# Mixing matmuls in two halves, and work moved among VectorE, GpSimd and ScalarE, in a one-block vision tower

## The chip, the cores and the metric

One Trainium2 chip, 8 cores, each with 4 of the 32 images (256 tokens) and no exchange between cores. The time is the device time of the slowest core in microseconds (us), as the median of several executions. A profile is one execution; its times count from the start of that core's span.

## The reference, cut to what matters

```
# token mixer: per image and feature h, a sum over n of complex numbers, at 1024 times t
h = 2*real(sum_n C[:,h,n] * (A[h,n]-1)/log A[h,n] * A[h,n]**t)        # (32, 64, 1024)
# attention on layernorm(h): 32 heads of 32, causal, rotary
h = h + attention(layernorm(h), wq, wk, wv, wo)
# feed-forward: the weight is looked up from 4 bits of qweight in lut4 (or 8 bits where a norm is over 64)
h = h + (layernorm(h) @ dequant(qweight, lut4).T + bias)
```

## The kernel before, in words

Every core holds its residual stream transposed: `resid` is 128 partitions x 8 groups x 256 tokens, in fp32. Features lie on partitions, tokens are the columns. All five engines have a program written out by hand; they meet through counting semaphores (`S[...]`), and every engine works through its own list in order. The order of the lists is therefore the order of the work.

**Mix.** The token mixer is one matrix product per position h (64 of them): a table of powers (64 columns, the stationary operand) by an input of 64 columns (16 powers x 4 images), in two accumulating fp32 matmuls, with `w1` and with `w2`. GpSimd (`table_first`, `input_second`) and VectorE (`table_cross`, `input_first`, `table_sum`) prepare the operands in eight parts of 8 positions (`MIX_PARTS`). TensorE runs the parts in order. ScalarE takes each part out of PSUM in `take_mix(c)`: the 64 output rows hold both halves b of the features, and two copies put them on partitions 0-63 and 64-127 of `resid`. Then it squares a chunk of two parts.

Between these ScalarE builds the diagonals of `coef`, sixteen in all (`diagonal(o)`): the tables `DIAGONALS_AT` (in the mix), `DIAGONALS_LN1` (beside the first layer norm) and `DIAGONALS_BETWEEN` (beside the products) say where each stands. Codebook step 0 needs all sixteen.

**First layer norm.** It is done for two pairs g of chunks. Sums come from TensorE, `mean(g)` and `variance(g)` are VectorE's, the square root ScalarE's. GpSimd subtracts the mean in four parts (`centre(g)`), VectorE multiplies each part by the deviation (`normalise(g, part)`), ScalarE rounds it to fp16 (`x_high`) and VectorE makes the rest (`x_low`), so that a value is held as two fp16 numbers.

**Weights.** 32 pieces of 512 KB come in order on the SP queue. ScalarE rounds a piece to fp16 (`piece_high`); then either VectorE makes the low part from the unscaled piece (a piece in `DVE_PIECES`), or ScalarE makes a second pass that scales the piece in place (`piece_scaled`) and GpSimd subtracts. `w_hi` counts the pieces in order.

**Products and codebook.** Twelve products of 24 matmuls (`product(n)`; three per k, for the high and low parts) follow; 2 and 3 need pieces 4 to 7, each at its k. In between, 64 codebook steps turn the bit planes into feed-forward weights: TensorE multiplies `coef` by one-hot masks (`codebook_step`), ScalarE copies one half out (`codebook_copy`), VectorE selects the other by the top bit (`codebook_select`), and a step reuses the PSUM bank of the step four before it. VectorE builds the masks of 8 steps in `one_hot(j)`, ahead of the select of the step at which d % 8 == `HOT_LEAD`. The first, `one_hot(0)`, follows `match_first`, `match_plane(1)` and `match_plane(2)`. Steps 0 to 2 stand in product 3, steps 3 to 9 in product 4. VectorE's list there:

```
rotate(0); match_first(); piece 4; match_plane(1)
n=2: rotate(1); qk_low(0); match_plane(2); one_hot(0)
n=3: rotate(2); qk_low(1); selects 0..2
n=4: rotate(3); qk_low(2); selects 3..9, one_hot(1) ahead of 4
```

ScalarE's list behind the layer norm: `scale_product(0)`, then for n = 0, 1, ...: `qk_high`, the diagonals of `DIAGONALS_BETWEEN[n]`, the pieces of `PIECES_AT[n]` (6; 7, 8; 9, 10; 11, 12; 13, 14; ...) with the codebook copies spread between their passes. GpSimd's list there is pieces 6, 7, 8 and so on, with the zeroing of `v_bd` and a reordering of x from product 3 on.

The functions that the change touches, and their callers:

Of the kernel before, what the change touches and what calls it, by code (L numbers as in the profile page):

```python
# [27 lines left out]
J = L // P  # L28
# [17 lines left out]
TOP = TOP_ROWS * TOP_ROW  # L46
HOTS, MASKS = 4, 4

HOT_LEAD = 4

HOT_BEHIND_PRODUCTS = 5

# [35 lines left out]

SCALE_1_AHEAD_OF = 8

DVE_PIECES = (1, 4, 21, 22, 25, 28)
POOL_PIECES = [m for m in range(PIECES) if m not in DVE_PIECES]

STEPS_AT = {3: 3, 4: 7, 5: 8, 6: 8, 7: 9, "out0": 10, "out1": 13, "ffn": 6}
# [13 lines left out]

LAST_QK_AT = 4

DIAGONALS_AT = (range(0), range(0), range(0, 1), range(1, 2), range(2, 3), range(3, 4), range(4, 5), range(0))

DIAGONALS_LN1 = ((range(5, 9), range(9, 10)), (range(10, 11), range(0)))

DIAGONALS_BETWEEN = {0: range(11, 13), 1: range(13, 14), 2: range(14, 16)}

ORDER_X_AT = (3, 4, 5, 6)

# [55 lines left out]
def build(nc, a, out):  # L174
    ctx = ExitStack()
    with ctx:
# [3 lines left out]
        def carver(region, words):  # L180
# [127 lines left out]

            "w1_ready w2_ready first_ready cross_ready table_ready mixed mix_copied squared "

            "presums_ready presum_squares mean_pe sum_pe mean1_ready ln1_step var_ready rstd_ready centred xn_ready "
            "x_hi x_lo x_ordered "

            "prod_pe scaled rotated qk_pe qk_hi qk_lo v_zero v_hi v_lo "
# [170 lines left out]
        def _(pe):  # L485
# [6 lines left out]
            def mix(part):  # L492
                c, first, stop = MIX_PARTS[part]
                for ready in ("table_ready", "w1_ready", "w2_ready"):
                    pe.wait_ge(S[ready], part + 1)
                if c >= 2 and first == 0:
                    pe.wait_ge(S["mix_copied"], c - 1)
                for h in range(first, stop):
                    o = MIX[c % 2][h // 8][0:HW, h % 8 * 64:(h % 8 + 1) * 64]
                    tab = table[:, c, h].rearrange("p a b -> p (a b)")  # L500
                    nc.tensor.matmul(o, tab, w1[:, c, h].rearrange("p r i -> p (r i)"), start=True, stop=False)  # L501
                    last = nc.tensor.matmul(o, tab, w2[c][:, h].rearrange("p r i -> p (r i)"), start=False, stop=True)
                    if h % 8 == 7:
                        last.then_inc(S["mixed"], 1)

# [249 lines left out]
        def _(act):  # L755
# [79 lines left out]
            def take_mix(c):  # L835

                for half in range(2):
                    for o in DIAGONALS_AT[2 * c + half]:
                        diagonal(o)
                    act.wait_ge(S["mixed"], 2 * c + half + 1)  # L840
                    src = MIX[c % 2][half][0:HW, :].rearrange("p (h b x) -> p b x h", b=2, x=J * IMAGES)
                    for b in range(2):
                        last = A_(resid_chunk(c)[b * HW:(b + 1) * HW, :, half * 8:half * 8 + 8], src[:, b], ACT.Copy)
                last.then_inc(S["mix_copied"], 1)
                act.wait_ge(S["mix_copied"], c + 1)
                A_(square[:, c // 2, :, :, c % 2 * HC:(c % 2 + 1) * HC].rearrange("p j i h -> p (j i) h"), resid_chunk(c),
                   ACT.Square).then_inc(S["squared"], 1)
# [187 lines left out]
        def _(dve):  # L1035
# [126 lines left out]
            def codebook_select(d):  # L1162

                e, (j, blk) = d // 4, part_of(d)
                if d % 4 == 0 and E_ORDER[e] % 2 == 0:
                    if j >= MASKS:
                        dve.wait_ge(S["dq_done"], 8 * (j - MASKS + 1))
                    V.tensor_scalar(top_mask[:, j % MASKS], top_words[:, :, 0:TOP_ROW], BYTES << j if j < 7 else (BYTES << j) - (1 << 32), None,
                                    ALU.bitwise_and).then_inc(S["top_ready"], 1)
                if d % 8 == HOT_LEAD and 8 <= d + 8 < STEPS + HOT_LEAD and d // 8 + 1 != HOT_BEHIND_PRODUCTS:  # L1170
                    one_hot(d // 8 + 1)
                dve.wait_ge(S["dq_copied"], d + 1)
                dve.wait_ge(S["top_ready"], j + 1)
                V.copy_predicated(wf[:, :, j, blk * P:(blk + 1) * P],  # L1174
                                  top_bytes[:, j % MASKS, blk * P:(blk + 1) * P].unsqueeze(1).broadcast_to([P, 2, P]),
                                  dq_upper(d)).then_inc(S["dq_done"], 1)
# [13 lines left out]
            def variance(g):  # L1190
# [2 lines left out]
                ln1.link(V.scalar_tensor_tensor(var[:, g], LN1[1][g], EPS, var[:, g], ALU.add, ALU.subtract))  # L1193
                V.reciprocal(var[:, g], var[:, g]).then_inc(S["var_ready"], 1)

            def normalise(g, part):
                dve.wait_ge(S["rstd_ready"], g + 1)
                dve.wait_ge(S["centred"], PARTS * g + part + 1)
                if g == 0 and part == 2:
                    dve.wait_ge(S["mix_copied"], CHUNKS)  # L1200
                if g == 1:
# [28 lines left out]
                         AX.X).then_inc(S["presums_ready"], 1)  # L1230
            piece_lo(1)
            mean(0)
            variance(0)
            normalise(0, 0)
            normalise(0, 1)
# [4 lines left out]
            x_low(0, 2)  # L1240
            mean(1)
            x_low(0, 3)
            variance(1)
            normalise(1, 0)
            for part in range(1, PARTS):
# [55 lines left out]

            rotate(0)
            match_first()
            for m in PIECES_LN1:
                piece_lo(m)
            match_plane(1)
            for n in range(2, 8):
                rotate(n - 1)
# [102 lines left out]
        def _(pool):  # L1411
# [66 lines left out]

            def centre(g):
                pool.wait_ge(S["mean1_ready"], g + 1)  # L1480
                for part in range(PARTS):
                    Gp.tensor_tensor(centred[:, g, groups(part)], pair_of(resid, g)[:, groups(part)], per_token(mean1[:, g], J // PARTS),  # L1482
                                     ALU.subtract).then_inc(S["centred"], 1)
            centre(0)
# [116 lines left out]
```

## Time and profile before

| what | us |
|---|---|
| time, median of 3 runs (lowest, highest) | 197.97 (197.01, 198.32) |
| the profiled execution, its own time | 197.52 |
| span of its slowest core (core 6) | 195.7 |
| spans of the other cores | 193.8 to 195.6 |
| busy on core 6: TensorE matmul / VectorE / ScalarE / GpSimd | 170.8 / 153.4 / 148.2 / 131.9 |

PE is TensorE's matmuls, PEld its weight loads, DVE VectorE, ACT ScalarE, POOL GpSimd, SP the queue that issues the DMAs. A row of a timeline gives the start, the time from the first start to the last end, the engine and line, the operation with its operands and shapes, the count, and in brackets how long the engine idled before and what ended that. An fp32 matmul leaves two records. Shapes are partitions x elements; 128*64 is a stationary operand of 128 rows and 64 columns.

### The profile page before, as it was taken

What the parts mean: (1) busy time and instruction counts of PE and PEld (TensorE: products, weight loads), DVE (VectorE), ACT (ScalarE), POOL (GpSimd) and SP (SyncE); (2) the same over time, 40 slices, a digit from 0 to 9 for tenths busy, and PEclk for the clock granted to TensorE, in tenths of its full rate; (3) what the DMA queues carried; (4) which work ended last, traced back from release to release, by engine and by line L of the source; (5) the groups of instructions that cost most, each with busy time, mean ns of one, the idle gap of its engine ahead of it and who ended that gap; (6) DMA issues with size and microseconds to landing.
All of it is one profiled execution on the core that took longest, in us unless ns stands there. A gap on an engine that the chain in (4) does not pass through costs nothing.

```text
span 195.7 us, 6121 instructions; the slowest of 8 cores (193.8 to 195.7 us)
## 1 busy us (share of the span) xinstructions
PE 170.8 (87%) x2558; PEld 128.8 (66%) x2558; DVE 153.4 (78%) x289; ACT 148.2 (76%) x296; POOL 131.9 (67%) x111
## 2 busy tenths in 40 slices
PE   0068899897987996999999999999799899799995
PEld 0067899752534553565664465549799899799994
DVE  5999999875999779768877999998847689566301
ACT  7999998966999798699996989957786445436300
POOL 0059999999599999998872478770764389684000
PEclk9999999999999998899999999999999999999999
DMA  5999400499300475634535366420000000000321
GB/s 86 293 343 333 157 2 3 168 251 300 141 2 0 134 225 180 209 108 118 147 91 197 107 205 196 157 99 3 0 3 3 5 3 2 3 3 0 109 58 54
DMA packets 7835, 22.02 MB, mean 113 GB/s; under 512 B 896, under 2 KB 3456, under 8 KB 7680
## 3 DMA queue, kind: packets, MB, share of 16 engines
q1 hardware_dynamic: 7808, 21.64, 36.5%
q8 instruction: 20, 0.33, 0.7%
q14 instruction: 7, 0.06, 0.1%
HBM read 20.59 MB, written 1.05 MB: 111 GB/s over the span
## 4 chain that ended last, share of the span: by engine, by line
PE 29%; POOL 25%; DVE 19%; ACT 15%; issue 5%; DMA 5%; DVEq 0%; POOLq 0%; ACTq 0%
PE bank L567 11%; PE bank L726 10%; POOL s_weights L1464 9%; PE bank L546 5%; POOL s_wf_region L1417 4%; ACT s_weights L764 4%; DMA s_stage<-in_w_pieces 4%; DVE s_wf_region L1174 3%; POOL s_work L1482 3%; ACT s_stage L770 2%; POOL s_wf_region L1422 2%; POOL s_work L1422 2%; ACT s_work L905 2%; ACT s_wf_region L865 2%; POOL s_work L1452 2%
## 5 line engine op out<-in xcount | busy, mean ns | idle before, releaser
L1464 POOL TENSOR_TENSOR s_weights<-s_stage,s_weights 128x1024 f16<-128x1024 f32 x23 | 53.0, 2316 | 13.3 <-ACT s_stage L770 13.3
L567 PE MATMUL bank<-s_weights,s_x_t 128*128 128x512 f16 x192 | 49.1, 386 | 3.4 <-POOL s_weights L1464 2.5
L1174 DVE CAST_PREDICATED s_wf_region<-s_top_mask,bank 128x256 f16<-128x256 uint8 x64 | 25.3, 418 | 14.4 <-ACT s_wf_region L865 13.3
L865 ACT ACTIVATE s_wf_region<-bank 128x256 f16<-128x256 f32 x64 | 23.5, 384 | 13.0 <-PE bank L546 12.6
L546 PEld LDWEIGHTS bank<-s_coef,s_words 128*128 128x128 fp8e4 x512 | 22.3, 99 | 13.4 <-DVE s_wf_region L1174 2.7
L764 ACT ACTIVATE s_weights<-s_stage 128x1024 f16<-128x1024 f32 x28 | 29.1, 1053 | 0.8 <-DMA s_stage<-in_w_pieces 0.7
L567 PEld LDWEIGHTS bank<-s_weights,s_x_t 128*128 128x128 f16 x192 | 16.7, 99 | 19.1 <-POOL s_weights L1464 2.3
L546 PE MATMUL bank<-s_coef,s_words 128*128 128x64 f16 x512 | 25.3, 194 | 4.2 <-DVE s_wf_region L1174 4.2
L657 PE MATMUL bank<-s_work,s_weights 128*128 128x128 f16 x384 | 25.9, 219 | 0.0
L770 ACT ACTIVATE s_stage<-s_stage 128x1024 f32<-128x1024 f32 x23 | 24.3, 1055 | 0.0
L726 PE MATMUL bank<-s_x_t,s_wf_region 128*128 128x128 f16 x384 | 22.4, 219 | 1.3 <-DVE s_resid L1339 1.3
L567 PE MATMUL bank<-s_weights,s_wf_region 128*128 128x512 f16 x96 | 22.8, 380 | 0.0
L726 PEld LDWEIGHTS bank<-s_x_t,s_wf_region 128*128 128x128 f16 x384 | 21.5, 98 | 1.4 <-DVE s_resid L1339 1.4
L657 PEld LDWEIGHTS bank<-s_work,s_weights 128*128 128x128 f16 x384 | 22.0, 98 | 0.1
L489 PE MATMUL bank<-s_ones 128*128 128x128 f32 x42 | 7.4, 347 | 11.6 <-ACT bank L806 11.4
L501 PE MATMUL bank<-s_weights,s_wf_region 128*64 128x64 f32 x128 | 15.2, 223 | 1.2 <-DVE s_wf_region L1127 1.0
L489 PEld LDWEIGHTS bank<-s_ones 128*128 128x128 f32 x42 | 6.8, 251 | 12.0 <-issue 11.4
L567 PEld LDWEIGHTS bank<-s_weights,s_wf_region 128*128 128x128 f16 x96 | 8.7, 98 | 8.9
L1159 DVE TENSOR_SCALAR s_words<-s_words 128x2048 int32<-128x2048 int32 x8 | 14.4, 1805 | 0.0
L1502 POOL TENSOR_TENSOR s_work<-s_work 128x512 f32<-128x512 f32 x8 | 8.2, 1043 | 8.8 <-DVE s_work L1289 8.8
L501 PEld LDWEIGHTS bank<-s_weights,s_wf_region 128*64 128x64 f32 x128 | 12.5, 138 | 1.6 <-DVE s_wf_region L1127 1.4
L1407 DVE SCALAR_TENSOR_TENSOR s_resid<-bank,s_resid 128x256 f32<-128x256 f32 (+1 forms) x9 | 3.4, 394 | 10.1 <-PE bank L726 8.4
(143 smaller groups left out, 356.2 us busy)
## 6 DMA issues: line engine op xcount, KB each, us to landing
s_stage<-in_w_pieces SPq DMA_DIRECT2D x28, 512.0 KB, 4.4
s_words<-in_plane_words SPq DMA_DIRECT2D x1, 3072.0 KB, 17.7
s_wf_region<-in_w_pieces SPq DMA_DIRECT2D x4, 512.0 KB, 6.3
out_h<-s_resid SPq DMA_DIRECT2D x7, 128.0 KB, 2.2
s_work<-in_c_t SPq DMA_DIRECT2D x1, 256.0 KB, 4.3
s_top_words<-in_top_words SPq DMA_DIRECT2D x1, 132.5 KB, 17.3
out_h<-s_resid SPq DMA_DIRECT2D x2, 64.0 KB, 1.6
s_const<-in_c_float SPq DMA_DIRECT2D x1, 111.0 KB, 3.3
```

The costliest lines, as they stand in the source:

```text
L489: nc.tensor.matmul(bank[:, 0:P], ones[:, :], ones[:, :], start=True, stop=True)
L501: nc.tensor.matmul(o, tab, w1[:, c, h].rearrange("p r i -> p (r i)"), start=True, stop=False)
L546: last = nc.tensor.matmul(view[:, g], hot[:, e % HOTS, d % 4 * 8 + g], coef[:, blk * 8 + g], start=True, stop=True)
L567: last = nc.tensor.matmul(G[n % 2][:, :], x[:, tile * P:(tile + 1) * P], weights[:, u % SLOTS, wp, k], start=(k == 0 and m == 0), stop=(k ...
L657: last = nc.tensor.matmul(OUTB[q % 2][:, half * P:(half + 1) * P], weights[:, u % SLOTS, wp, k, jo % 4 * P:(jo % 4 + 1) * P], o_t[:, xp, k ...
L726: last = nc.tensor.matmul(bank[:, at], wf[:, wp, k, jo * P:(jo + 1) * P], x_t[:, xp, k, tile_cols(t)], start=(k == 0 and m == 0 and jo == ...
L764: hi = A_(weights[:, u % SLOTS, 0, 2 * q:2 * q + 2].rearrange("p k o -> p (k o)"), staged(m), ACT.Copy, scale=WS)
L770: A_(staged(m), staged(m), ACT.Copy, scale=WS).then_inc(S["w_hi"], 1)
L865: A_(wf[:, :, j, blk * P:(blk + 1) * P], low, ACT.Copy).then_inc(S["dq_copied"], 1)
L1159: V.tensor_scalar(hot_words[:, at:at + 2].rearrange("p e w -> p (e w)"), words[:, 0], shift[0], 0x40 * BYTES, shift[1], ALU.bitwise_and).t ...
L1174: V.copy_predicated(wf[:, :, j, blk * P:(blk + 1) * P], top_bytes[:, j % MASKS, blk * P:(blk + 1) * P].unsqueeze(1).broadcast_to([P, 2, P] ...
L1464: Gp.tensor_tensor(w[:, 1], staged(m), w[:, 0], ALU.subtract).then_inc(S["w_lo_pool"], 1)
```

## The change

1. Each mixing matmul is split by feature half: the table is loaded for output partitions 0-63 and for 64-127, and each half multiplies 32 of the 64 input columns. The result lies in PSUM as `resid` wants it, so one copy of 128 partitions takes each part. 2. Nine diagonals, not five, stand in the mix; six beside the layer norm as before, one behind it. 3. VectorE subtracts the mean of part 0 of each pair, reading it from PSUM, and GpSimd of parts 1 to 3. 4. Piece 6 joins `DVE_PIECES`: ScalarE's second pass of it goes, VectorE makes its low part behind that of piece 4, GpSimd goes on with piece 7. 5. `one_hot(1)` stands ahead of the select of step 2, not 4.

```diff
-HOT_LEAD = 4
+HOT_LEAD, FIRST_HOT_LEAD = 4, 2
-DVE_PIECES = (1, 4, 21, 22, 25, 28)
+DVE_PIECES = (1, 4, 6, 21, 22, 25, 28)
-DIAGONALS_AT = (range(0), range(0), range(0, 1), range(1, 2), range(2, 3), range(3, 4), range(4, 5), range(0))
-DIAGONALS_LN1 = ((range(5, 9), range(9, 10)), (range(10, 11), range(0)))
-DIAGONALS_BETWEEN = {0: range(11, 13), 1: range(13, 14), 2: range(14, 16)}
+DIAGONALS_AT = (range(0), range(0, 1), range(1, 3), range(3, 5), range(5, 6), range(6, 8), range(8, 9), range(0))
+DIAGONALS_LN1 = ((range(9, 13), range(13, 14)), (range(14, 15), range(0)))
+DIAGONALS_BETWEEN = {0: range(15, 16)}
...
                 for h in range(first, stop):
-                    o = MIX[c % 2][h // 8][0:HW, h % 8 * 64:(h % 8 + 1) * 64]
                     tab = table[:, c, h].rearrange("p a b -> p (a b)")
-                    nc.tensor.matmul(o, tab, w1[:, c, h].rearrange("p r i -> p (r i)"), start=True, stop=False)
-                    last = nc.tensor.matmul(o, tab, w2[c][:, h].rearrange("p r i -> p (r i)"), start=False, stop=True)
+                    for k, w in enumerate((w1[:, c, h], w2[c][:, h])):
+                        for b in range(2):
+                            last = nc.tensor.matmul(MIX[c % 2][h // 8][b * HW:(b + 1) * HW, h % 8 * J * IMAGES:(h % 8 + 1) * J * IMAGES], tab,
+                                                    w[:, b * J:(b + 1) * J].rearrange("p j i -> p (j i)"), start=(k == 0), stop=(k == 1))
...
-                    src = MIX[c % 2][half][0:HW, :].rearrange("p (h b x) -> p b x h", b=2, x=J * IMAGES)
-                    for b in range(2):
-                        last = A_(resid_chunk(c)[b * HW:(b + 1) * HW, :, half * 8:half * 8 + 8], src[:, b], ACT.Copy)
+                    src = MIX[c % 2][half][:, 0:8 * J * IMAGES].rearrange("p (h x) -> p x h", x=J * IMAGES)
+                    last = A_(resid_chunk(c)[:, :, half * 8:half * 8 + 8], src, ACT.Copy)
...
-                if d % 8 == HOT_LEAD and 8 <= d + 8 < STEPS + HOT_LEAD and d // 8 + 1 != HOT_BEHIND_PRODUCTS:
+                if d % 8 == (HOT_LEAD if d >= 8 else FIRST_HOT_LEAD) and 8 <= d + 8 < STEPS + HOT_LEAD and d // 8 + 1 != HOT_BEHIND_PRODUCTS:
                     one_hot(d // 8 + 1)
...
+            def centre_first(g):
+                V.tensor_tensor(centred[:, g, groups(0)], pair_of(resid, g)[:, groups(0)], per_token(LN1[0][g], J // PARTS),
+                                ALU.subtract).then_inc(S["centred_dve"], 1)
             def normalise(g, part):
-                dve.wait_ge(S["centred"], PARTS * g + part + 1)
+                if part:
+                    dve.wait_ge(S["centred"], (PARTS - 1) * g + part)
+                else:
+                    dve.wait_ge(S["centred_dve"], g + 1)
...
             mean(0)
+            centre_first(0)
             variance(0)
...
             x_low(0, 3)
+            centre_first(1)
             variance(1)
...
-            for m in PIECES_LN1:
-                piece_lo(m)
+            piece_lo(4)
+            piece_lo(6)
             match_plane(1)
...
             def centre(g):
-                for part in range(PARTS):
+                for part in range(1, PARTS):
```

## Rows read from the trace of the kernel before

**Rows 1.** The page: TensorE busy and its granted clock, 40 slices of the span.

```profile
PE   0068899897987996999999999999799899799995
PEclk9999999999999998899999999999999999999999
```

**Rows 2.** Timeline of PE in the products (start us, us, instructions, idle before).

```profile
59.77 1.47 PE L567 MATMUL bank<-s_weights,s_x_t 128*128 128x512 f16 x6 [1.85 <-POOL s_weights L1464]
...
65.40 0.40 PE L546 MATMUL bank<-s_coef,s_words 128*128 128x64 f16 x8
...
72.92 0.81 PE L567 MATMUL bank<-s_weights,s_x_t 128*128 128x512 f16 x3
75.65 0.39 PE L546 MATMUL bank<-s_coef,s_words 128*128 128x64 f16 x8 [1.93 <-DVE s_wf_region L1174]
```

**Rows 3.** Groups by form, first 60 us: busy us, mean ns, idle before.

```profile
L501 PE MATMUL bank<-s_weights,s_wf_region 128*64 128x64 f32 x128 | 15.2, 223 | 1.2 <-DVE s_wf_region L1127 1.0
...
L1417 POOL TENSOR_TENSOR s_wf_region<-s_work 128x512 f32<-128x512 f32 x8 | 8.6, 1075 | 0.2
...
L1422 POOL TENSOR_TENSOR s_work<-s_work 128x512 f32<-128x512 f32 x4 | 4.3, 1063 | 0.0
```

**Rows 4.** Timeline of PE: one product, and the value products.

```profile
48.25 5.35 PE L567 MATMUL bank<-s_weights,s_x_t 128*128 128x512 f16 x24 [0.68 <-DVE s_x_t L1208]
...
132.04 1.42 PE L631 MATMUL bank<-s_work 128*64 128x64 f16 x72
```

**Rows 5.** Groups by form: copies of ScalarE out of PSUM.

```profile
L843 ACT ACTIVATE s_resid<-bank 64x256 f32<-64x256 f32 x16 | 6.0, 374 | 1.1 <-PE bank L502 0.9
...
L859 ACT ACTIVATE s_x_t<-bank 128x256 f16<-128x256 f32 x8 | 3.1, 384 | 2.6 <-DVE bank L1203 2.6
```

**Rows 6.** Timeline of VectorE in the first layer norm.

```profile
37.60 0.29 DVE L1193 SCALAR_TENSOR_TENSOR s_work<-bank,s_work 128x128 f32<-128x128 f32 x1 [0.44 <-PE bank L509]
...
39.84 0.43 DVE L1203 TENSOR_TENSOR bank<-s_work,bank 128x256 f32<-128x256 f32 x1 [0.96 <-POOL s_work L1482]
...
46.74 0.43 DVE L1203 TENSOR_TENSOR bank<-s_work,bank 128x256 f32<-128x256 f32 x1 [1.93 <-POOL s_work L1482]
```

**Rows 7.** Timeline of GpSimd: pieces (L1464) and centring (L1482).

```profile
41.74 4.23 POOL L1464 TENSOR_TENSOR s_weights<-s_stage,s_weights 128x1024 f16<-128x1024 f32 x2
45.91 2.79 POOL L1482 TENSOR_TENSOR s_work<-s_resid,s_work 128x256 f32<-128x256 f32 x4
...
52.98 2.60 POOL L1464 TENSOR_TENSOR s_weights<-s_wf_region,s_weights 128x1024 f16<-128x1024 f32 x1 [2.18 <-ACT s_wf_region L770]
...
55.54 4.17 POOL L1464 TENSOR_TENSOR s_weights<-s_wf_region,s_weights 128x1024 f16<-128x1024 f32 x1
```

**Rows 8.** Timeline of ScalarE behind the first product.

```profile
49.54 0.68 ACT L889 ACTIVATE s_work<-bank,s_const 128x512 f32<-128x512 f32 x1
50.11 0.90 ACT L832 ACTIVATE s_coef<-s_lut_parts,s_const 128x256 f16<-128x256 f16 x2
50.91 1.05 ACT L764 ACTIVATE s_weights<-s_wf_region 128x1024 f16<-128x1024 f32 x1
51.85 1.05 ACT L770 ACTIVATE s_wf_region<-s_wf_region 128x1024 f32<-128x1024 f32 x1
```

**Rows 9.** Timeline of VectorE: pieces (L1150), match plane (L1220), one_hot (L1159).

```profile
52.36 1.23 DVE L1150 SCALAR_TENSOR_TENSOR s_weights<-s_wf_region,s_weights 128x1024 f16<-128x1024 f32 x1
53.50 4.22 DVE L1220 SCALAR_TENSOR_TENSOR s_words<-s_words,s_const_i 128x2048 int32<-128x2048 int32 x1
...
61.90 3.04 DVE L1159 TENSOR_SCALAR s_words<-s_words 128x2048 int32<-128x2048 int32 x1
...
72.15 3.03 DVE L1159 TENSOR_SCALAR s_words<-s_words 128x2048 int32<-128x2048 int32 x1
```

**Rows 10.** Windows 76:100, core 6, then core 3 (busy us per engine, granted clock).

```profile
76.00:100.00 24.00, 24.00 (x275) 14.64 (x272) 18.96 (x40) 21.20 (x42) 21.95 (x17) 0.93 0.47 142
...
76.00:100.00 24.00, 23.96 (x304) 15.10 (x305) 20.01 (x44) 23.45 (x46) 24.00 (x18) 1.00 0.50 151
```

More of the change, by code:

```diff
@@ L309, in build @@
             "w1_ready w2_ready first_ready cross_ready table_ready mixed mix_copied squared "
-            "presums_ready presum_squares mean_pe sum_pe mean1_ready ln1_step var_ready rstd_ready centred xn_ready "
+            "presums_ready presum_squares mean_pe sum_pe mean1_ready ln1_step var_ready rstd_ready centred xn_ready centred_dve "
             "x_hi x_lo x_ordered "
```

## The prediction

> **What bounds the kernel now.** I read the page first, then the TensorE waits in order of time, then each engine that those waits name, backwards, always on the slowest core (core 6). The page's slices show TensorE at 8 or 9 tenths from about 20 us on, nearly always at the full granted clock [rows 1]. From 76 to 100 us it is busy 24.00 of 24.00 us on core 6 and 23.96 on core 3 [rows 10], so whatever reaches that stretch earlier should end earlier by as much; nothing in the change touches the code behind it. Ahead of it the two long TensorE waits of the product stage are 1.85 us ahead of 59.77 (for the low part of weight piece 7, from GpSimd) and 1.93 us ahead of 75.65 (codebook step 8, for a select on VectorE) [rows 2]. The question is which of these the change takes away, and what is late next.
>
> **The mix.** 256 records (two per fp32 matmul) run in about 15.2 us, one per 59 ns [rows 3]. Every matmul becomes two of half the columns, on output partitions 0-63 and 64-127: 512 records. Their price alone is not in the trace; the bounds: if two halves run side by side, 512 records at 59 ns per pair give the same 15.2 us; if one after the other at the old rate, 30.4 us. The nearest row is the value product, which also alternates between the two output halves: 72 matmuls of 64 columns in 1.42 us [rows 4], 17 ns each when some 0.2 us of drain is taken off. A 512-column one takes 5.35 / 24 = 0.22 us [rows 4], so 64 columns one after the other need 27 ns: the halves do overlap there. I take 15.2 us, and keep 30.4 as the other end (fp16 rows do not prove fp32). Less than 15.2 would give nothing: GpSimd needs 1.07 + 1.06 us per part [rows 3], eight times.
> The Trainium skill, page "TensorEngine Tiling (Array Packing)", speaks for and against: under Key Properties, different tiles run weight loads and matmuls in parallel; under Instruction Overhead, a matmul of few columns takes as long as one of about 60. By the first the mix stays at 15.2 us, by the second alone, with no overlap, it nears 30; the value rows side with the first.
>
> **ScalarE's copies.** Sixteen copies of 64 partitions, 374 ns, become eight of 128 partitions and as many elements each; another 128x256 copy out of PSUM takes 384 ns [rows 5]. 8 x 0.375 = 3.0 us go, and four diagonals more come into the mix, 4 x 0.40 = 1.6 us (two diagonals take from 50.11 to 50.91, [rows 8]). Neither ends the mix: the last copy waits for the last matmul, and the first normalisation waits for sums made by GpSimd (the 0.44 us ahead of 37.60, [rows 6]). I cost this at a gain of 0.0 here; if the cover were gone, 0.4 us either way. Its worth is later: four diagonals fewer on ScalarE behind the first product.
>
> **Centring on VectorE.** VectorE idles 0.96 us ahead of 39.84 and 1.93 us ahead of 46.74 for the first centred part of each pair [rows 6]. It now makes that part itself, in 0.34-0.43 us; in the first pair that lies in the 0.44 us wait named above, so it is free. GpSimd centres three parts, not four, 2.79 / 4 = 0.70 us each [rows 7]. So pair 0 is 0.6 to 0.7 us earlier, pieces 2 and 3 behind it on GpSimd too. In pair 1 most of the 1.93 us does not come through: the square root is only some 0.3 us earlier (its statistics start behind pair 0), piece 5's two passes stand ahead of the copies on ScalarE, and parts 1 to 3 still follow GpSimd. I take 0.75 us for the point where ScalarE turns to the first product (49.54, now about 48.8); bounds 0.5 and 1.0.
>
> **Piece 6 and the diagonals behind it.** From 50.11 ScalarE now runs two diagonals, two passes of piece 6, one diagonal, two passes of piece 7 [rows 8]. It loses two diagonals before piece 7 is ready (0.8 us) and the second pass of piece 6 (0.94 us, 50.91 to 51.85): piece 7 is ready 0.75 + 1.75 = 2.5 us earlier. GpSimd, rid of piece 6, starts piece 7 at about 52.8 instead of 55.54 [rows 7]. The 1.85 us wait of product 2 goes, and product 3 starts some 2.2 us earlier (0.75 + 1.85, less 0.4 for the rotation of product 1, below).
>
> **What is late next.** VectorE pays 1.14 us for piece 6 (53.50 - 52.36, [rows 9]); less 0.75 its queue stands 0.4 us later: the two further match planes, the rotation of product 1 and one_hot(0) wait behind it, and step 0 of the codebook needs one_hot(0), which ends at 61.90 + 3.04 = 64.94 now [rows 9]. It will end near 65.3, and step 0 starts at 65.4 as before [rows 2]. So the 2.2 us turn into a wait ahead of step 0: by itself this part gains nothing at the end.
> These VectorE operations are as long as they are because GpSimd's pieces and they take turns: piece 6 took 2.60 and piece 7 4.17 us [rows 7] where one takes 2.1 alone (two in 4.23), and the match plane at 53.50 took 4.22, 2.14 of them behind piece 6's end [rows 7, 9].
>
> **one_hot(1) two steps earlier.** It stood between the selects of steps 3 and 4 for 3.03 us at 72.15 [rows 9], and step 8, which reuses the PSUM bank of step 4, waited for it: 1.93 us and 0.17 of drain that is shown as busy. Ahead of select 2 it delays what step 6 needs, which TensorE reaches three steps and a transpose later; step 8 then comes at 72.92 + 0.65 = 73.6 [rows 2] instead of 75.65. Gain 2.1 us; step 16 gives back about 0.2, as one_hot(2) still stands between the selects of 11 and 12. ScalarE's copy of step 8 still stands behind two passes of piece 14 and comes some 2 us after the step; the four banks let TensorE run four steps ahead of it, so I cost that at nothing (without the banks it would be those 2 us).
>
> **The sum.** Mix 0, centring and piece 6 together 0, one_hot(1) -1.95: the stretch from 76 us on starts 1.95 us earlier. The profiled execution took 197.52 us (span 195.7 and 1.8 around it), 0.45 under the median of 197.97; on the median: 196.0 us. Its own range, 195.3 to 196.7, from 0.5 either way in the centring, and a bit more for the slowest of eight cores.
>
> **Rivals.**
> *GpSimd gets in first.* The sum hangs on who goes first near 52.8 us. VectorE asks for piece 6 at 53.50 - 0.75 = 52.75; piece 7 is ready at 50.11 + 0.40 + 2 x 0.95 + 1.05 + 0.08 (the hand-over from ScalarE's end at 52.90 to 52.98, [rows 7, 8]) - 0.75 = 52.79. 0.04 us decide. If GpSimd wins, piece 6 ends 2.1 us later, piece 8 slips in ahead of the match plane, one_hot(0) and step 0 come 2.1 us later, and the gain of the earlier one_hot(1) is eaten: 198.0 us, no change. For it: the gap is below what I can place. Against: VectorE asks first, and in the rows the one that asked first went first (piece 6 before the match plane, the match plane before piece 7).
> On this the Trainium skill, page "SBUF — State Buffer", section Who interferes with whom, says that the one that issues first holds the shared port for the whole instruction; by that rule VectorE wins and the time is 196.0.
> *The halves do not overlap in fp32: slower.* Place: the mix. 30.4 - 15.2 us more, less 0.5 that TensorE has to spare there and the 1.95 gained: +12.7, 210.7 us. It turns the sign from about 69 ns per pair of records, where 59 are now (2.5 us over 256 pairs). Against it the value rows.
> *More comes through.* If VectorE's match planes do not have to wait for GpSimd, step 0 comes with product 3, up to 2.2 us earlier: about 194.2. Against: GpSimd always has a piece ready then.
>
> **How the numbers follow.** Forecast 0.52, GpSimd first 0.28, no overlap 0.10, more 0.05, something else 0.05. 1% (1.98 us) is about what a measurement of this kernel tells from no change; the forecast lies on it. Core 6's granted clock was 0.93 on average from 76 to 100 us, against 1.00 on core 3 [rows 10], behind the wait that goes; without it a slow core may save more, so I put 0.32 of the 0.52 beyond 1%. Faster 0.32 + 0.05 + 0.03 = 0.40, slower 0.10 + 0.02 = 0.12, same 0.48. The range takes the forecast and the first rival: 195.2 to 198.6.
>
> **What would show it.** Mix: 512 records within the same 16 us, two starting almost together; if they follow each other at 59 ns, the mix ends near 50 us. Centring: no wait of VectorE for GpSimd ahead of part 0. Piece 7: no TensorE wait within product 2, but one of about 2 us ahead of step 0. one_hot(1): no wait ahead of step 8, which starts near 73.6. The order of pieces 6 and 7 in the two queues near 52.8 tells the forecast from its first rival. I am wrong if the clock falls in the new wait, or if the later stretch does not keep its length.

## The result, and the profile after

Four executions of the changed kernel took 194.64, 195.01, 195.81 and 204.51 us, median 195.41, beside 197.84 for the kernel before; on the executions in which all cores kept their clock the ratio is 0.986 (0.982 to 0.991). The forecast was 196.0, with a range from 195.2 to 198.6; the executions in which all cores kept their clock have a median of 195.01, 1 us under the forecast and just under the range. The 204.51 is no accident: six more executions gave 194.92 once, 204.2 to 204.5 four times and 213.4 once, a median of 204.42. The change shortens the path by 2.0 us, close to the forecast, for other reasons than the prediction gave; it ends a clock dip, which the prediction named and did not count; and its split of the mix puts some core's TensorE at half clock in five of nine counted executions, which the prediction missed altogether. (Executions in which pairs of cores were granted a clock below 0.90 on average, which the kernel before has too, two of 59, are left out of the counts below.)

The profiled execution took 195.81 us, its slowest core (4) 194.0. The page, TensorE busy and granted clock in 40 slices, beside [rows 1]:

```profile
PE   0059899897998699999999999998699899799995
...
PEclk9999999999999999999999999999999999999999
```

The mix by form on core 4 (busy us, mean ns | idle before), beside [rows 3]: twice the records in the same 15.2 us, from the first record to the last 16.05 to 16.15 us on every core, before and after.

```profile
L503 PE MATMUL bank<-s_weights,s_wf_region 128*64 128x32 f32 x256 | 15.2, 223 | 0.8 <-DVE s_wf_region L1128 0.7
L503 PE MATMUL bank<-s_work,s_wf_region 128*64 128x32 f32 x128 | 7.7, 223 | 0.0
L503 PE MATMUL bank<-s_wf_region 128*64 128x32 f32 x128 | 7.6, 223 | 0.0
```

VectorE on core 4 (start us, us), beside [rows 6, 9]: it centres part 0 itself at 37.65, and takes pieces 4 and 6 back to back from 52.01. Core 4 starts the mix at 19.84, core 6 of the rows before at 19.40. Counted from there the match plane (L1228) comes 0.35 us later than in the kernel before, where the prediction had 0.4, and one_hot(0) still takes 3.03 us. one_hot(1) now takes 1.71 us on every core; before it took 3.03 on core 6 and 2.44 to 3.22 on the others.

```profile
37.65 0.42 DVE L1198 TENSOR_TENSOR s_work<-s_resid,bank 128x256 f32<-128x256 f32 x1
...
52.01 2.36 DVE L1151 SCALAR_TENSOR_TENSOR s_weights<-s_wf_region,s_weights 128x1024 f16<-128x1024 f32 x2
54.29 4.22 DVE L1228 SCALAR_TENSOR_TENSOR s_words<-s_words,s_const_i 128x2048 int32<-128x2048 int32 x1
...
62.70 3.03 DVE L1160 TENSOR_SCALAR s_words<-s_words 128x2048 int32<-128x2048 int32 x1
...
69.22 1.71 DVE L1160 TENSOR_SCALAR s_words<-s_words 128x2048 int32<-128x2048 int32 x1
```

GpSimd starts piece 7 at 53.19, not 55.54 [rows 7], 2.8 us earlier counted from the first mix record:

```profile
53.19 3.18 POOL L1474 TENSOR_TENSOR s_weights<-s_wf_region,s_weights 128x1024 f16<-128x1024 f32 x1 [3.30 <-ACT s_wf_region L772]
```

TensorE in the products, beside [rows 2]: product 2 (53.57) has no wait, the transposes ahead of product 3 wait 0.57 us for VectorE's rotation, step 0 waits 1.85 us for one_hot(0), and step 8 (74.03) follows without one.

```profile
53.57 5.34 PE L569 MATMUL bank<-s_weights,s_x_t 128*128 128x512 f16 x24
59.48 0.66 PE L582 MATMUL bank<-s_const,s_work 128*128 128x128 f32 x4 [0.57 <-DVE s_work L1266]
...
65.87 0.39 PE L548 MATMUL bank<-s_coef,s_words 128*128 128x64 f16 x8 [1.85 <-DVE s_words L1160]
...
74.03 0.40 PE L548 MATMUL bank<-s_coef,s_words 128*128 128x64 f16 x8
```

Cores start the mix some tenths of a us apart, so from here on the measure is the **path**: from the first mix record to the first matmul of product 8. It is 80.55 to 80.60 us before (82.28 on core 6, whose clock dipped) and 78.51 to 78.58 after, 2.03 us less. Its two ends, on core 3 before and on core 4 after:

```profile
19.81 0.33 PE L501 MATMUL bank<-s_weights,s_wf_region 128*64 128x64 f32 x2 [0.39 <-DVE s_wf_region L1127]
...
100.39 2.75 PE L567 MATMUL bank<-s_weights,s_wf_region 128*128 128x512 f16 x12
```

```profile
19.84 0.31 PE L503 MATMUL bank<-s_weights,s_wf_region 128*64 128x32 f32 x4
...
98.41 2.75 PE L569 MATMUL bank<-s_weights,s_wf_region 128*128 128x512 f16 x12
```

From product 8 to the end the eight cores take 94.3 us on average before and 94.4 after.

### The profile page after: what moved, and what is told of

The parts are those of the page before. It is cut to its first block, busy times and chain, and to the rows that moved or that the text cites. A ratio compares the mean times of both kernels' runs of the same rounds, so it can differ in the third digit from the quotient of the medians.

```text
span 194.0 us, 6623 instructions; the slowest of 8 cores (191.8 to 194.0 us)
## 1 busy us (share of the span) xinstructions
PE 170.0 (88%) x2814; PEld 128.7 (66%) x2814; DVE 153.5 (79%) x292; ACT 142.8 (74%) x287; POOL 129.9 (67%) x108
## 4 chain that ended last, share of the span: by engine, by line
PE 33%; DVE 27%; POOL 19%; ACT 11%; issue 5%; DMA 4%; DVEq 0%; POOLq 0%
PE bank L569 13%; PE bank L728 10%; PE bank L548 5%; POOL s_wf_region L1427 4%; DVE s_words L1228 4%; POOL s_weights L1474 3%; DMA s_stage<-in_w_pieces 3%; DVE s_wf_region L1175 3%; DVE s_words L1160 2%; POOL s_work L1492 2%; POOL s_wf_region L1432 2%; POOL s_work L1432 2%; ACT s_weights L766 2%; ACT s_stage L772 2%; DVE s_weights L1151 2%
## 5 line engine op out<-in xcount | busy, mean ns | idle before, releaser
L1474 POOL TENSOR_TENSOR s_weights<-s_stage,s_weights 128x1024 f16<-128x1024 f32 x23 | 55.0, 2404 | 12.0 <-ACT s_stage L772 12.0
L569 PE MATMUL bank<-s_weights,s_x_t 128*128 128x512 f16 x192 | 47.7, 379 | 1.1 <-DVE s_x_t L1216 0.6
L866 ACT ACTIVATE s_wf_region<-bank 128x256 f16<-128x256 f32 x64 | 25.0, 434 | 13.4 <-PE bank L548 13.2
L766 ACT ACTIVATE s_weights<-s_stage 128x1024 f16<-128x1024 f32 x28 | 29.9, 1083 | 2.2 <-DMA s_stage<-in_w_pieces 2.2
L772 ACT ACTIVATE s_stage<-s_stage 128x1024 f32<-128x1024 f32 x23 | 25.0, 1088 | 0.0
L728 PE MATMUL bank<-s_x_t,s_wf_region 128*128 128x128 f16 x384 | 22.4, 219 | 1.3 <-DVE s_resid L1349 1.3
L489 PE MATMUL bank<-s_ones 128*128 128x128 f32 x42 | 7.9, 370 | 11.8 <-ACT bank L808 11.8
L503 PE MATMUL bank<-s_weights,s_wf_region 128*64 128x32 f32 x256 | 15.2, 223 | 0.8 <-DVE s_wf_region L1128 0.7
L489 PEld LDWEIGHTS bank<-s_ones 128*128 128x128 f32 x42 | 7.5, 279 | 12.1 <-issue 11.8
L503 PEld LDWEIGHTS bank<-s_weights,s_wf_region 128*64 128x64 f32 x256 | 13.4, 138 | 1.2 <-DVE s_wf_region L1128 1.0
L1160 DVE TENSOR_SCALAR s_words<-s_words 128x2048 int32<-128x2048 int32 x8 | 13.0, 1627 | 0.0
```

Source lines behind the costliest of these rows:

```text
L489: nc.tensor.matmul(bank[:, 0:P], ones[:, :], ones[:, :], start=True, stop=True)
L503: last = nc.tensor.matmul(MIX[c % 2][h // 8][b * HW:(b + 1) * HW, h % 8 * J * IMAGES:(h % 8 + 1) * J * IMAGES], tab, w[:, b * J:(b + 1) * ...
L569: last = nc.tensor.matmul(G[n % 2][:, :], x[:, tile * P:(tile + 1) * P], weights[:, u % SLOTS, wp, k], start=(k == 0 and m == 0), stop=(k ...
L728: last = nc.tensor.matmul(bank[:, at], wf[:, wp, k, jo * P:(jo + 1) * P], x_t[:, xp, k, tile_cols(t)], start=(k == 0 and m == 0 and jo == ...
L766: hi = A_(weights[:, u % SLOTS, 0, 2 * q:2 * q + 2].rearrange("p k o -> p (k o)"), staged(m), ACT.Copy, scale=WS)
L772: A_(staged(m), staged(m), ACT.Copy, scale=WS).then_inc(S["w_hi"], 1)
```

## The experiments

Theory A is the prediction's sum: one_hot(1) brings it all, centring and piece 6 together 0. Theory B: what counts is that the weight pieces reach GpSimd earlier. For the long executions, theory C: the split mix lets the clock fall; theory D: something else does. A core whose clock fell to half in the mix is called fallen. Ratios are to the kernel before, run beside it.

**Only one_hot(1) moved** (the kernel before, otherwise unchanged).

```
-HOT_LEAD = 4
+HOT_LEAD, FIRST_HOT_LEAD = 4, 2
-if d % 8 == HOT_LEAD and ...
+if d % 8 == (HOT_LEAD if d >= 8 else FIRST_HOT_LEAD) and ...
```

> The kernel before with only one_hot(1) moved two selects earlier. Measure: the stretch from the first mix record to the first matmul of product 8, 80.58 us before and 78.55 us after the whole change. Theory A (the prediction's sum: the gain is one_hot(1)'s, the rest is worth 0): 78.6, step 8 about 2.1 us earlier, total -1.95 us. Theory B (the gain is that the weight pieces reach ScalarE and GpSimd earlier, one_hot(1) by itself only moves a wait): about 80.4, and the wait that leaves step 8 is seen again at a later step or product.

The path is 80.21 to 80.28: 0.35 us, not 2.0. Step 8 does come 2.1 us earlier on half of the cores, but the wait is paid further on. TensorE on core 0, the waits behind step 0:

```profile
82.83 0.39 PE L546 MATMUL bank<-s_coef,s_words 128*128 128x64 f16 x8 [1.59 <-DVE s_wf_region L1174]
```

This is step 16, and VectorE and GpSimd show why: one_hot(2), asked for at 79.37, stands behind the end of a GpSimd piece (80.39) and a memset, and takes 2.99 us.

```profile
79.37 2.99 DVE L1159 TENSOR_SCALAR s_words<-s_words 128x2048 int32<-128x2048 int32 x1
```

```profile
76.17 4.22 POOL L1464 TENSOR_TENSOR s_weights<-s_stage,s_weights 128x1024 f16<-128x1024 f32 x2
80.33 0.95 POOL L1474 MEMSET s_work<- 128x1024 f32 x1
```

On core 1, and three others, two waits of about 0.65 us stand ahead of steps 6 and 7 instead, and step 8 comes only 0.5 us earlier:

```profile
72.71 0.41 PE L546 MATMUL bank<-s_coef,s_words 128*128 128x64 f16 x8 [0.63 <-DVE s_wf_region L1174]
...
74.42 0.41 PE L546 MATMUL bank<-s_coef,s_words 128*128 128x64 f16 x8 [0.66 <-DVE s_wf_region L1174]
```

What differs is one_hot(1). On core 0 it finds 0.22 us of a GpSimd piece still to run, on core 1 1.40 us, and on both it ends 1.1 us behind that piece. GpSimd and VectorE on core 0, then on core 1:

```profile
66.89 2.14 POOL L1464 TENSOR_TENSOR s_weights<-s_stage,s_weights 128x1024 f16<-128x1024 f32 x1
...
68.81 1.30 DVE L1159 TENSOR_SCALAR s_words<-s_words 128x2048 int32<-128x2048 int32 x1
...
69.10 2.13 POOL L1464 TENSOR_TENSOR s_weights<-s_stage,s_weights 128x1024 f16<-128x1024 f32 x1
...
69.83 2.50 DVE L1159 TENSOR_SCALAR s_words<-s_words 128x2048 int32<-128x2048 int32 x1
```

Even so the total is 196.56 us, ratio 0.994 (0.991 to 0.997), a gain of more than 0.35 us; see the slowest core, below.

**one_hot(1) put back** (the changed kernel).

```
-HOT_LEAD, FIRST_HOT_LEAD = 4, 2
+HOT_LEAD, FIRST_HOT_LEAD = 4, 4
```

> The changed kernel with one_hot(1) back between the selects of steps 3 and 4. Same stretch as measure. Theory A: all the gain goes, 80.5, with a wait of about 1.9 us ahead of step 8 as before. Theory B: the stretch stays near 78.7, with a short wait (about 0.4 us) at step 8.

The path is 78.93 to 78.99: 0.4 us lost, 1.64 kept. At its old place one_hot(1) takes 1.58 us here and one_hot(2) 1.41 (2.44 and 2.08 on core 0 before), and step 8 waits little:

```profile
74.50 0.39 PE L548 MATMUL bank<-s_coef,s_words 128*128 128x64 f16 x8 [0.26 <-DVE s_wf_region L1175]
```

Theory A falls. All four executions had a core at half clock (204.2 to 205.4 us).

**Piece 6 back on GpSimd** (the changed kernel, ScalarE's second pass of it too).

```
-DVE_PIECES = (1, 4, 6, 21, 22, 25, 28)
+DVE_PIECES = (1, 4, 21, 22, 25, 28)
-            piece_lo(6)
```

> The changed kernel with piece 6 back on GpSimd and its scaling pass back on ScalarE. Same stretch. Theory A: piece 6 on VectorE is worth 0, so 78.6, or 0.4 us less since step 0 comes earlier; a wait of about 1.1 us in product 2 comes back and the one ahead of step 0 shrinks by as much. Theory B: half of the gain goes, about 79.5, with a wait behind step 8 or in a later product for a piece.

The path is 79.45 to 79.50: piece 6 is worth 0.92 us. On core 0 the wait of product 2 is back, a second one stands at step 16, and one_hot(2) takes 3.03 us again:

```profile
59.00 1.47 PE L569 MATMUL bank<-s_weights,s_x_t 128*128 128x512 f16 x6 [1.82 <-POOL s_weights L1473]
82.05 0.39 PE L548 MATMUL bank<-s_coef,s_words 128*128 128x64 f16 x8 [1.58 <-DVE s_wf_region L1175]
```

Step 0 comes 0.82 us earlier than in the changed kernel and nothing of it is left at product 8. One execution without a core at half clock took 196.07, the other three 204.7 to 206.5.

**GpSimd centres all four parts** (the changed kernel).

```
-            centre_first(0)
...
-            centre_first(1)
...
-                for part in range(1, PARTS):
+                for part in range(PARTS):
```

> The changed kernel with GpSimd centring all four parts of each pair. Same stretch. Both theories: ScalarE turns to the first product 0.75 us later (bounds 0.5 and 1.0) and everything up to step 0 moves with it. Theory A: the stretch is 79.3. Theory B: 79.3 to 79.4. If GpSimd's piece 7 now goes ahead of VectorE's piece 6, 2 us more by either.

The path is 79.31 to 79.35: 0.77 us more, with product 0 starting 0.4 and product 3 0.77 us later than in the changed kernel. The 0.75 of the prediction was right, and it comes through. Total 202.9 to 204.5 us in three executions, each with a core at half clock.

**The changed kernel again.**

> The changed kernel once more. In the runs of three of its variants, one to three cores out of eight kept a granted clock of 0.5 from 22 to 50 us, within the mix, and took 10 us longer; one of the four executions of the changed kernel had two such cores. Theory C (the split mix does it): about one core in seven, so most executions of eight cores have one and take 204 to 205 us; the others 194.6 to 195.8. Theory D (the variants or a disturbance did it): nearly all executions 194.6 to 195.8.

In four of five executions a core fell. In the profiled one it is core 5, at 202.4 us; the others took 192.0 to 193.5. Core 5 (us, busy of PE, PEld, DVE, ACT, POOL, granted clock):

```profile
19.00:21.40 2.40, 2.06 (x64) 1.95 (x64) 2.37 (x6) 2.40 (x4) 2.32 (x3) 1.00 0.95 349
21.40:22.00 0.60, 0.00 (x0) 0.00 (x0) 0.60 (x2) 0.60 (x2) 0.60 (x1) 1.00 0.42 161
22.00:23.00 1.00, 0.96 (x24) 0.96 (x24) 1.00 (x2) 1.00 (x3) 1.00 (x2) 0.70 0.38 135
23.00:27.00 4.00, 4.00 (x80) 4.00 (x80) 4.00 (x8) 3.10 (x7) 4.00 (x5) 0.50 0.02 6
...
40.00:46.00 6.00, 6.00 (x113) 5.94 (x111) 0.00 (x0) 2.49 (x6) 0.00 (x0) 0.50 0.01 3
...
49.00:52.00 3.00, 3.00 (x25) 2.87 (x25) 2.62 (x8) 2.16 (x7) 3.00 (x3) 0.88 0.97 365
```

Core 6 of the same execution, same stretches:

```profile
21.40:22.00 0.60, 0.05 (x2) 0.00 (x0) 0.60 (x3) 0.60 (x2) 0.60 (x1) 1.00 0.76 311
22.00:23.00 1.00, 0.89 (x30) 0.90 (x32) 1.00 (x3) 1.00 (x3) 1.00 (x2) 1.00 0.34 112
23.00:27.00 4.00, 4.00 (x144) 4.00 (x142) 4.00 (x8) 3.97 (x11) 4.00 (x5) 1.00 0.02 6
```

Both cores idle between 21.4 and 22.0, where TensorE waits for the table of the mix's second part. On core 5 the clock goes from 2.4 to 1.2 GHz just behind that wait, x80 records fit where x144 did, and it is back only at 49.7 us, in the sums of the layer norm: the mix takes 26.28 us instead of 16.1. The same fall behind the same wait stands in the profiles of four kernels, on all five cores that fell in them.

**The split alone** (the kernel before with the split matmuls and the eight copies).

```
-o = MIX[c % 2][h // 8][0:HW, h % 8 * 64:(h % 8 + 1) * 64]
-nc.tensor.matmul(o, tab, w1[:, c, h]..., start=True, stop=False)
-last = nc.tensor.matmul(o, tab, w2[c][:, h]..., start=False, stop=True)
+for k, w in enumerate((w1[:, c, h], w2[c][:, h])):
+    for b in range(2):
+        last = nc.tensor.matmul(MIX[c % 2][h // 8][b * HW:(b + 1) * HW, ...], tab, w[:, b * J:(b + 1) * J]..., start=(k == 0), stop=(k == 1))
```

> The kernel before with only the split of the mix and the eight copies of 128 partitions. Theory C: most executions have a core with a clock of 0.5 in the mix, 207 to 208 us; the others as before, 197 to 198.5, and the stretch from the first mix record to product 8 is 80.5 us on cores at full clock (the split by itself is worth 0). Theory D: all executions 197 to 198.5.

On cores at full clock the path is 80.58 to 80.61, as before, and the six executions without a fallen core give a ratio of 1.002 (0.998 to 1.006): the split and its copies are worth nothing. Six of the other executions had a fallen core, 204.3 to 206.6 us.

**The rest without the split.** The changed kernel with the diff above the other way round: the mix and its sixteen copies as before; nine diagonals in the mix, centring, piece 6 and one_hot(1) as changed.

> The changed kernel with the mix and its sixteen copies of 64 partitions as before; nine diagonals stay in the mix, centring and piece 6 on VectorE and one_hot(1) stay. Theory C: no execution has a low clock in the mix; the stretch to product 8 is 78.5 us (up to 0.4 more if sixteen copies and nine diagonals are too much for ScalarE in the mix), total 194.6 to 195.8 in all executions. Theory D: the low clock stays, in half the executions or more.

194.52 to 195.22 us in all six executions, ratio 0.986 (0.982 to 0.990), path 78.50 to 78.56, and no core fell. So theory C holds: all of the gain is in the rest, all of the long executions come with the split.

**Both halves on the same output partitions** (the changed kernel; o is rows 0 to 63, the halves side by side in columns, each half's two matmuls in a row, sixteen copies).

```
-MIX[c % 2][h // 8][b * HW:(b + 1) * HW, h % 8 * J * IMAGES:(h % 8 + 1) * J * IMAGES]
+MIX[c % 2][h // 8][0:HW, (h % 8 * 2 + b) * J * IMAGES:(h % 8 * 2 + b + 1) * J * IMAGES]
```

> The changed kernel with the split matmuls both on output partitions 0 to 63, the second half behind the first, and sixteen copies; still 512 records of 32 columns. If the price of 32 columns is hidden only by the two column tiles (the prediction's no-overlap rival): 512 records at 59 ns, mix 30.4 us, 209 us. If a record costs by its columns: mix 16.1 us, 195.3 us. Clock: if it is the 32 columns that let it fall, it falls here too; if it is the use of two halves of the array, it does not.

The 256 records of one operand, on core 0:

```profile
L502 PE MATMUL bank<-s_weights,s_wf_region 128*64 128x32 f32 x256 | 29.9, 223 | 0.4 <-DVE s_wf_region L1128 0.4
```

From first to last record 29.83 us on every core, 58 ns each: a record of 32 columns costs what one of 64 did (59 ns), and the two column halves had hidden one in two. Cores at full clock took 205.1 to 206.8 us, and their path is 91.90 to 91.94: 13.4 us above the changed kernel and 11.3 above the kernel before, where the second rival had 14.7 and 12.7. (The total of 225.1 us is not compared: in the profiled execution four cores were granted 0.81 from 65 us on, and in every other one four or more had a mean clock of 0.87.) In the profiled execution no core lost its clock in the mix. But TensorE, twice as long at the first part, does not wait behind it here (busy 0.60 of 0.60 us from 21.4 to 22.0 on core 0), so this run does not tell whether the 32 columns or the two halves matter for the clock.

**The wait filled** (the changed kernel).

```
 for part in range(len(MIX_PARTS)):
+    if part == 1:
+        warm(5, SC[1])
     mix(part)
```

> The changed kernel, split mix included, with five 128x128 matmuls on the matrix of ones between the first and the second part of the mix, where TensorE waits 0.66 us; in every core looked at the clock fell within 1.2 us behind that wait. Theory E (the wait lets it fall, the split only leaves too little behind it): no core with a low clock in the mix, 194.6 to 195.8 us in all executions. Theory F (the split matmuls themselves are too little wherever they stand): cores still fall, 204 to 205 us in half the executions or more.

None of 48 cores fell; 194.53 to 195.35 us in all six, ratio 0.984 (0.981 to 0.987). Core 0 in the same stretches, with TensorE busy through the former wait:

```profile
21.40:22.00 0.60, 0.60 (x12) 0.56 (x9) 0.60 (x2) 0.60 (x1) 0.60 (x2) 1.00 0.46 139
22.00:23.00 1.00, 1.00 (x15) 0.88 (x14) 1.00 (x3) 1.00 (x2) 1.00 (x2) 1.00 0.05 17
23.00:27.00 4.00, 4.00 (x144) 4.00 (x142) 4.00 (x8) 3.79 (x9) 4.00 (x5) 1.00 0.03 6
```

**Only the first part whole, and only the first part split** (the changed kernel; in the second, part == 0; the copies go by the same test).

```
+if part > 0:
     for k, w in enumerate((w1[:, c, h], w2[c][:, h])):
...
+else:
+    o = MIX[c % 2][h // 8][0:HW, h % 8 * 64:(h % 8 + 1) * 64]
...
```

> The changed kernel with the first of the eight parts of the mix as before (whole matmuls, two copies of 64 partitions), the other seven split. The 0.66 us wait between parts 1 and 2 stays. If the split matmuls ahead of the wait let the clock fall: no core falls, 195 us throughout. If it is those behind the wait: as in the changed kernel, a core in six, most executions 204 to 205 us.

> The counterpart: only the first part of the mix is split, the other seven are whole. If the split matmuls ahead of the wait let the clock fall: a core in six falls behind the wait, and as the whole matmuls follow it may come back before 50 us. If it is those behind the wait: no core falls, 195 us.

With the first part whole and seven split no core of 88 fell. With only the first part split none of 40 stayed down either, but three had a mean clock of 0.991, a short dip, in three of five executions; those cores were no later than others (193.6 to 193.8), and the profiled execution has none, so where it lies is not known. Together, as far as these counts go: it takes a split part ahead of the wait to lose the clock, and split parts behind it to keep it lost. (The kernel with the first part whole took 196.33 us although its path is 78.52 to 78.58: behind product 8 its cores take 94.8 to 96.5 us, 1.2 more in the mean than the changed kernel's, on core 0 with a wait of 1.28 us ahead of transposes. The cause is open.)

**GpSimd first.** The rest without the split, with a memset between VectorE's pieces 4 and 6, of 128 and then of 512 elements.

```
 piece_lo(4)
+V.memset(nudge[:, :], 0.0)
 piece_lo(6)
```

> The rest without the split, with a memset of 128 elements on VectorE between its pieces 4 and 6, so that it asks for piece 6 some 0.15 to 0.2 us later than GpSimd for piece 7. The prediction's first rival, by itself: GpSimd goes first, piece 6 ends and step 0 starts 2.1 us later, the stretch to product 8 is 80.5 us, total 196.8. If VectorE still goes first: 78.7 and 195.0.

> As the run with the small memset, with 512 elements instead of 128, so that VectorE asks for piece 6 some 0.5 to 0.6 us later. If GpSimd's piece 7 now goes first, the first rival's price: piece 6 and step 0 2.1 us later, 80.5 us to product 8, total 196.8. If VectorE still goes first: 0.5 later, 79.1 and 195.4.

The order turned on no core: paths 78.57 to 78.62 and 78.97 to 79.05, 0.06 and 0.47 us more. GpSimd, then VectorE, core 0, 512 elements:

```profile
53.35 3.66 POOL L1475 TENSOR_TENSOR s_weights<-s_wf_region,s_weights 128x1024 f16<-128x1024 f32 x1 [3.31 <-ACT s_wf_region L771]
```

```profile
53.47 0.48 DVE L1315 MEMSET s_nudge<- 128x512 f32 x1
53.87 1.16 DVE L1151 SCALAR_TENSOR_TENSOR s_weights<-s_wf_region,s_weights 128x1024 f16<-128x1024 f32 x1
```

GpSimd's record begins 0.52 us ahead of piece 6, yet piece 6 runs its 1.16 us and GpSimd's piece takes 3.66, 1.5 more than the 2.1 it needs alone. Whether GpSimd asks later than its record begins, or the memset held the ports for VectorE, is open; the rival's price of 2.1 us was not measured.

**Two candidates** on the rest without the split: VectorE takes pieces 5 and 6 in place of 4 and 6 (the first line below); and, further, piece 14 behind select 14, with GpSimd's piece 9 held until one_hot(0) is done.

```
+DVE_PIECES = (1, 5, 6, 21, 22, 25, 28)
...
+DVE_PIECES = (1, 5, 6, 14, 21, 22, 25, 28)
...
+                if d == 14:
+                    piece_lo(14)
...
+                if m == 9:
+                    pool.wait_ge(S["hot_ready"], 1)
```

> A candidate: the mix whole, as in the run of the rest without the split, and VectorE takes pieces 5 and 6 where it took 4 and 6. ScalarE's second pass of piece 5 falls away just ahead of the first product, that of piece 4 comes back where ScalarE waits for statistics. Theory B: the pieces behind come 0.6 us earlier, the stretch from the first mix record to product 8 is 77.9 to 78.0 instead of 78.5 us, total 194.3. Theory A: the stretch stays at 78.5 as step 8 is not touched.

> A second candidate: as the one before, and VectorE also takes piece 14, behind the select of step 14, and GpSimd takes piece 9 only when one_hot(0) is done. Theory B: GpSimd and ScalarE are freed of 2.1 and 0.95 us in the stretch that they set, 77.1 us to product 8, total 193.4; step 0 comes up to 2 us earlier without a gain of its own. Theory A: 76.5, all of the 2 us ahead of step 0 come through.

The first: path 77.94 to 78.00, as theory B had it, total 194.29 us (193.92 to 194.83), ratio 0.981 (0.978 to 0.984), no core fell. The second brings step 0 1.8 us earlier, but its path is 77.0 on four cores and 78.1 on the other four, and the total is 194.39, the same within the spread. These two are the fastest measured.

## Why the prediction was right and wrong

**The sum: right in size, wrong in its terms.** It forecast 1.95 us on the path and 2.03 came. Its steps up to step 0 held: no price for split and copies on the path, 0.77 us for the centring (0.75), no wait in product 2, step 0 where it was, 1.85 us waiting ahead of it. That the sum comes out is in part luck: the step of it that failed is "centring and piece 6 together 0, one_hot(1) -1.95", and in it the term "step 16 gives back about 0.2, as one_hot(2) still stands between the selects of 11 and 12". Alone, one_hot(1) moved gives 0.35, since step 16 waits 1.6 us (or steps 6 and 7 wait 1.3 together, the steps that the prediction took to be reached late enough); all the rest gives 1.64 without it; in the changed kernel piece 6 is worth 0.92, the centring 0.77 and the place of one_hot(1) 0.4. (The moved diagonals were not tried by themselves.) The reason is the length of one_hot. With GpSimd idle it takes 1.22 us. Where a GpSimd instruction is running when it starts, it ends 1.08 to 1.10 us behind that instruction, or behind a memset that directly follows it, in all 800 such cases of the 17 profiles, so that it takes up to 3.25. I took 3.03 us as fixed and moved the instruction; but pieces 6 to 12 leave GpSimd earlier, and then one_hot(1) and one_hot(2) find it elsewhere in its queue (1.71 and 1.31 us on core 0 after, 2.44 and 2.08 before). That the time won by pieces 6 and 7 was lost again at step 0 was true, and still not the end of it.

**The slowest core: named, and left at nothing.** This is the term that puts the time below the forecast's range: the prediction gave it only "a bit more for the slowest of eight cores", and it measures 0.9 us. In the kernel before, core 6 around the wait ahead of step 8 (same columns as above):

```profile
73.50:75.60 2.10, 0.23 (x2) 0.00 (x0) 2.10 (x3) 2.10 (x5) 2.10 (x3) 1.00 0.74 244
75.60:76.80 1.20, 1.15 (x20) 0.82 (x21) 1.20 (x4) 0.82 (x2) 1.20 (x3) 1.00 0.86 201
76.80:80.30 3.50, 3.50 (x23) 2.06 (x20) 2.68 (x7) 2.23 (x5) 3.50 (x2) 0.51 0.35 108
```

Such a dip shows as a mean clock of 0.991. Of 57 executions of the kernel before, 43 had at least one such core, 70 of 456 cores in all, which took 196.2 us where the others took 194.5. The 14 executions without one took 196.95 us in the mean, the other 43 198.18. Where the wait at step 8 is gone there is none: on no core of 56 with only one_hot(1) moved, on none of 256 in all unsplit kernels without that wait. The one dip with a profile begins 1.2 us behind the wait. So the mean core gained 2.42 us (194.77 to 192.35 in the rest without the split: 2.05 of path, 70/456 x 1.7 = 0.26 of dips, 0.1 elsewhere), and the slowest core another 0.64 (it was 1.31 above the mean and is 0.68): 3.06 us, 197.88 to 194.81. It is why one_hot(1) alone brought 1.2 us in the mean total (197.88 to 196.69) for 0.35 of path. Dips and slowest core together are the 0.9 us. With them in it the forecast would have been near 195, and its weight beyond 1%, not on "same".

**The mix: right in length, and the clock was not asked for.** The mix was weighed for overlap alone, and costed at 0. 32 executions of kernels with the whole mix split and the wait as it was had 34 fallen cores of 256, in 21 of the 32; 89 of kernels with an unsplit mix had none. Over the nine counted executions of the changed kernel five are above 204 us. The prediction did write "I am wrong if the clock falls in the new wait"; it fell in an old one, 0.66 us long, which cost nothing as long as the records around it were whole. The Trainium skill, page "TensorE: Matmul & The Clock Gate", section "What's actually happening", says that the throttled clock is the default and that activity releases it. The first half agrees with the 1.2 GHz behind the wait; beside the second stand the rows of core 5, busy 4.00 of 4.00 us at 0.50 and not released until the sums.

**The rivals.** No overlap of the halves: its price was near (29.83 us of mix for 30.4, 11.3 us above the kernel before for 12.7), its condition does not hold. The same run bears out the Trainium skill, "TensorEngine Tiling (Array Packing)", Instruction Overhead, that few columns take as long as about 60: 58 ns for 32, 59 for 64. GpSimd first happened on no core of any kernel with piece 6 on VectorE. In the changed kernel VectorE's record begins 0.02 to 0.03 us ahead of GpSimd's, but the "0.04 us" that were to decide it were not the margin: with GpSimd's record 0.52 us ahead VectorE still went first. The prediction cited the Trainium skill, "SBUF — State Buffer", section Who interferes with whom: who issues first holds the shared ports. Either the start of a record is not that issue, or this run disagrees. The third rival, that step 0 comes with product 3, did not happen, and an earlier step 0 was not enough where it came: with piece 6 back on GpSimd step 0 is 0.82 us earlier and the path longer, and in the second candidate it is 1.8 us earlier and half of the cores kept none of it.

## What to carry to other kernels

An instruction that two engines' shared resource stretches has no fixed length: before moving it, ask what the other engine will be doing at its new place and, once that engine runs earlier, at its other places. On eight cores the time is the slowest core's, so a wait that sometimes costs a core its clock is worth its chance over eight cores, in either direction. A rewrite of matmuls that keeps the time has still to be looked at for the granted clock on every core, over several executions; here a wait of 0.66 us ahead of split matmuls cost 10 us on one core in eight, and five dummy matmuls in it cost nothing.

## What the runs showed of the hardware that was not expected

- fp32 matmuls of 64 weight columns on the two column halves run side by side: 512 records in 16.09 us, where 512 on one half take 29.83.
- TensorE can keep 1.2 GHz while it is busy all the time: 27 us from 22.4 us on core 5, with split fp32 records at 20 per us to the end of the mix at 45.9.
- A wait of 0.66 us was followed by the lower clock on 13% of cores when split records stood on both sides of it, and on none of 88 when those ahead of it were whole, nor of 48 when the wait was filled.
- one_hot, the same instruction on the same data size, took 1.22 to 3.25 us: it ended 1.08 to 1.10 us behind the GpSimd instruction, or the memset right after it, that was running when it started.
